# Starting the next unit's forward transforms inside the last feed-forward product group

**Profile.** The page is one execution under the profiler, slowest core; times in us unless marked ns, Lnnn a source line. Parts: engine busy times, 40 slices in busy tenths (PEclk is TensorE's granted clock), DMA queues, the critical chain, the costliest instruction groups (busy, mean ns, idle before and its releaser), DMA issues.

```text
span 1375.1 us, 24172 instructions
## 1 busy us (share of the span) xinstructions
PE 1243.0 (90%) x6464; PEld 1029.9 (75%) x6464; DVE 1095.1 (80%) x3556; ACT 981.1 (71%) x1762; POOL 822.6 (60%) x774
## 2 busy tenths in 40 slices
PE   3459999999999999999999999999999999999998
PEld 2347778778777878877787887778787777878886
DVE  6788887888788778788778878878887887888752
ACT  6777777877776776777777777777777777877630
POOL 2646567567556656655765765666575566667530
PEclk7669999999999999999999999999999999999999
DMA  6221111111111110111111011111101111111000
GB/s 208 92 79 54 62 62 54 48 39 46 62 61 62 38 62 23 61 62 61 62 38 62 23 61 62 61 54 46 52 33 61 62 61 50 51 38 47 32 31 31
DMA packets 29498, 77.53 MB, mean 56 GB/s; under 512 B 4320, under 2 KB 4448, under 8 KB 29408
## 3 DMA queue, kind: packets, MB, share of 16 engines
q1 hardware_dynamic: 29408, 76.69, 16.3%
HBM read 59.90 MB, written 16.78 MB: 56 GB/s over the span
## 4 chain that ended last, share of the span: by engine, by line
DVE 39%; PE 35%; issue 15%; ACT 9%; DVEq 1%; DMA 0%; SPq 0%; POOL 0%; ACTq 0%; POOLq 0%
PE bank L348 10%; PE bank L350 10%; PE bank L349 10%; DVE rest L701 5%; DVE rest L711 4%; DVE w L716 3%; DVE top L696 3%; DVE ninth L708 3%; DVE next L705 3%; DVE t_lo L797 3%; PE bank L467 3%; ACT wo_s L489 2%; ACT qs L489 2%; DVE stats L687 2%; DVE act_in L728 1%
## 5 line engine op out<-in xcount | busy, mean ns | idle before, releaser
L348 PE MATMUL bank<-aw_hi,t_hi 128*128 128x288 f32 (+1 forms) x768 | 252.8, 329 | 1.1 <-DVE t_lo L797 1.1
L350 PE MATMUL bank<-aw_hi,t_lo 128*128 128x288 f32 (+1 forms) x768 | 252.9, 329 | 0.0
L349 PE MATMUL bank<-aw_lo,t_hi 128*128 128x288 f32 (+1 forms) x768 | 252.7, 329 | 0.0
L650 POOL TENSOR_TENSOR qs<-qs,ke_i 128x512 f32<-128x512 f32 x64 | 82.6, 1291 | 283.1 <-ACT ke_i L554 283.1
L348 PE MATMUL bank<-bt_hi,t_hi 128*128 128x512 f32 x512 | 202.8, 396 | 1.2 <-DVE t_lo L797 1.1
L350 PE MATMUL bank<-bt_hi,t_lo 128*128 128x512 f32 x512 | 202.9, 396 | 0.0
L349 PE MATMUL bank<-bt_lo,t_hi 128*128 128x512 f32 x512 | 202.8, 396 | 0.0
L348 PEld LDWEIGHTS bank<-aw_hi,t_hi 128*128 128x128 f32 x768 | 144.9, 189 | 14.0 <-issue 1.3
L349 PEld LDWEIGHTS bank<-aw_lo,t_hi 128*128 128x128 f32 x768 | 144.9, 189 | 12.8
L350 PEld LDWEIGHTS bank<-aw_hi,t_lo 128*128 128x128 f32 x768 | 145.0, 189 | 11.5
L583 ACT ACTIVATE w<-bank,neg_max 128x128 f32<-128x128 f32 x256 | 73.0, 368 | 89.1 <-DVE rest L701 89.1
(11 more groups left out here) (114 smaller groups left out, 3522.2 us busy)
## 6 DMA issues: line engine op xcount, KB each, us to landing
xa<-x SPq DMA_DIRECT2D x32, 512.0 KB, 3.3
c<-ctx SPq DMA_DIRECT2D x64, 256.0 KB, 3.7
res<-x SPq DMA_DIRECT2D x32, 512.0 KB, 4.1
out<-y SPq DMA_DIRECT2D x32, 512.0 KB, 3.0
y<-b_t SPq DMA_DIRECT2D x10, 256.0 KB, 3.1
res<-a_t SPq DMA_DIRECT2D x6, 256.0 KB, 4.0
y<-a_t SPq DMA_DIRECT2D x5, 256.0 KB, 3.5
act_in<-a_t SPq DMA_DIRECT2D x5, 256.0 KB, 4.4
```

The costliest lines, as they stand in the source:

```text
L348: nc.tensor.matmul(dst, st[0], mv_[0], start=start, stop=False)
L349: nc.tensor.matmul(dst, st[0], mv_[1], start=False, stop=False)
L350: return nc.tensor.matmul(dst, st[1], mv_[0], start=False, stop=stop)
L650: tt(qs[:, :], qs[:, :], ke_i[:, s, :], ALU.mult).then_inc(q_terms, 1)
```

**Starting point.**

| What | us |
|---|---|
| median of 3 runs | 1377.38 (1376.52 to 1378.04) |
| profiled execution, span | 1375.1 |
| TensorE busy | 1243.0 (90%) |
| VectorE busy | 1095.1 (80%) |
| ScalarE busy | 981.1 (71%) |
| GpSimd busy | 822.6 (60%) |

**Reference program.**

```python
q, k, v = heads(layernorm(x)), heads(ctx), heads(ctx)
corr = ifft(fft(q) * conj(fft(k))).real          # over the 128 positions
w, idx = top_k(corr, 9); w = softmax(w)
out = sum_i w[i] * v[min(idx[i] + pos, L - 1)]
x = x + out
xf = layernorm(x)
top_vals, top_idx = top_k(xf @ Wr.T, 16)         # of 64 experts
G = scatter(softmax(top_vals))
h = einsum('nd,krd->nkr', xf, A)                 # 64 x 16 columns
x = x + 2.0 * einsum('nkr,kdr->nd', h * G, B)
```

**Patch.** KE and Q of unit u + 1 are issued by TensorE before the fifth of the eight chunks of h group 0 (s = 0), or before the seventh of the eight chunks of the second y half (s = 1), instead of after the group; without a feed-forward product they stay at the end. ScalarE makes ke_i's two copies right after ke_r's.

```diff
-            def h_group(g, j):
+            def h_group(g, j, unit_after=None):
                 lo, hi = GROUPS[g]
                 for c in range(NC):
+                    if g == 0 and c == 4 and unit_after is not None:
+                        start_unit(unit_after)
...
-            def y_half(h, j):
+            def y_half(h, j, unit_after=None):
                 for c in range(NC):
+                    if h == 1 and c == 6 and unit_after is not None:
+                        start_unit(unit_after)
...
-                        h_group(0, j)
+                        h_group(0, j, u + 1 if att else None)
...
-                        y_half(1, j)
-                    if att and (s == 0 or more):
+                        y_half(1, j, u + 1 if att and more else None)
+                    if att and (s == 0 or more) and not ffn:
                         start_unit(u + 1)
...
                         copy(ke_r[HALF:L, s, :], P_KE[0:HALF, :]).then_inc(ke_r_out, 1)
+                        after(act, e_terms, u - 1)
+                        copy(ke_i[0:HALF, s, :], P_KE[HALF:L, :])
+                        nc.scalar.activation(ke_i[HALF:L, s, :], P_KE[HALF:L, :], ACT.Copy, scale=sign[HALF:L, :])\
+                            .then_inc(ke_i_out, 1)
...
                         swapped(qs, P_Q).then_inc(q_swapped, 1)
 
-                        after(act, e_terms, u - 1)
-                        copy(ke_i[0:HALF, s, :], P_KE[HALF:L, :])
-                        nc.scalar.activation(ke_i[HALF:L, s, :], P_KE[HALF:L, :], ACT.Copy, scale=sign[HALF:L, :])\
-                            .then_inc(ke_i_out, 1)
```

**Effect.** The edit cost 0.73% of the run time.

The kernel after takes 1386.71 us (1385.92 to 1388.66), the kernel before in the same comparison 1376.95 us (1376.02 to 1378.04): ratio 1.0073, 95% interval 1.0059 to 1.0088. It is 9.8 us slower, where 21 us less had been forecast. The profiled execution has a span of 1386.8 us, 11.7 us over the one of before.

What follows compares the result with a forecast made beforehand. The prediction took TensorE as nearly full, about 41 us a middle row, losing mostly its wait for w behind VectorE's chain. 1377.4 - 30 (y) + 8 (h) was given as about 1356 us, range 1336 to 1387.

Steps and rivals of the forecast that it cites:

- The forecast price of the h step: Beside the h group: KE waits for the exponentials and h ends later; estimated +0.25 us a row, +8 us.
- earlier gates: On VectorE, beside the h group: they pay back part of h ending 1.4 us later or more; included in +0.25 us a row.
- TensorE can follow: In the y unit: zo_lo ends 1.2 us earlier, VectorE's 1.06 us hold-up goes, TensorE gains about 1.0 us a row, -30 us.
- The rival that was named: GpSimd's shift doesn't free VectorE; stalled h delays gating, transposes and t_lo 1.0 us in 30 rows: about 1407 us; slower 0.24.
- GpSimd's shift: Beside the y group: GpSimd's chain from we to zo_lo should start about 1.2 us earlier and free VectorE.
- The sum as written: Whole kernel: 1377.4 us, less 30 for the y unit, plus 8 for the h group, given as about 1356 us.

**Why the prediction was wrong.**

**The main cause of the slowdown.** KE and Q, 1.4 us of TensorE, now stand in front of h's last four chunks. VectorE gates h's 512 columns only when its last product is done, 0.80 us after the weights are ready, and behind that stand the gated h's transposes, the statistics and the low parts that TensorE's next products wait for. TensorE's part of the change alone made the kernel 34 us slower (1411.7 us); without its h half, with KE and Q moved only in y, it took 1377.5 us, as before; and the whole change with only Q's 0.7 us put back behind h took 1369.4 us, 17 us less, though KE still came right behind the exponentials. It is Q's move in h that turns a gain of 8 us into a loss of 10.

**The sum hid that the two parts need each other.** ScalarE's earlier ke_i alone cost 18 us (1395.2 us), since with KE at the end of a unit its copies hold up wt_hi, the copy of w's transposes. Together the parts cost 9.8 us: ke_i early lets VectorE reach its maxima in time, so TensorE no longer idles 1.7 us at KE for late exponentials in every other row. The forecast price of the h step, 0.25 us a row, came out at 0.27 (19.28 to 19.55 on average), but not by the forecast mechanism, so that the two agree is luck in part: earlier gates were to pay some of it back, yet the gating waits for h in every row. Even rows lost 0.89 us (18.66 to 19.55), and odd rows, which had been the slower ones, gained 0.35 (19.90 to 19.55).

**The step that failed: "TensorE can follow".** The forecast took 1.0 us a row off the y unit, because GpSimd's zo_lo would stop holding VectorE up. Up to there the mechanism was right: in the y units the masked sum went from 1.35 to 0.29 us, and w's transposes start 1.1 us sooner after the correlations. The Trainium skill says as much in "SBUF — State Buffer", section "Who interferes with whom": "A DVE instruction with two SBUF inputs contends with a GpSimd instruction that reads SBUF". The trace agrees: the sum and zo_lo each read two tensors of SBUF, and the sum's 1.35 us ended 0.16 us behind GpSimd's zo_lo.

But the step from y to h took 20.99 us on average after and 21.04 before. The forecast had not followed ScalarE's queue past that point. In the kernel before, ScalarE was idle when w's transposes ended and copied them at once as wt_hi:

```profile
669.91 0.60 ACT L489 ACTIVATE wt_hi<-bank 128x512 fp32r<-128x512 f32 x1 [1.21 <-PE bank L414]
```

After the change it runs without a gap through exponentials, the normalisation of act_in, four copies of KO and ke_r, and the moved ke_i copies, 1.3 us, come on top, ahead of wt_hi, whose input was done 1.7 us before. TensorE's wait moved from w to wt_lo, which follows wt_hi: between 200 and 1300 us, 45.4 us of waits for w became none, and 6.1 us of waits for wt_lo became 24.9. With the ke_i copies of the row's first unit cut to an eighth of their columns, which leaves out most of ke_i, the kernel took 1376.4 us, 10 us less. With them back in their old place at the start of a row the step from y to h did shrink, to 20.30 us, but the time returned in the h unit, where VectorE was late again (1393.9 us in all). ScalarE's work up to the swap of we is a chain of its own, and the one reordering within it that was run didn't shorten it.

**What the forecast left out: the first rows.** Of 11.7 us between the two profiled executions, 5.9 us are lost in the first four rows. There TensorE's part alone lost 3.5 us and ScalarE's part alone 1.3. In the first two rows, which have no feed-forward product, the ke_i copies cost time: in the second row TensorE's wait for wt_lo grew from 0.85 to 2.44 us. The four kernels that make ke_i early in both units take 93.7 to 95.6 us from the first to the fifth correlation product, the three that make it late 92.0 to 92.8. TensorE's granted clock there differs from run to run (0.7, 0.6 and 0.6 of full speed in the first three fortieths of the span before; 0.9, 0.7 and 0.6 after), and these rows were not changed by themselves in any run, so how much of the 5.9 us belongs to the copies stays open.

**The rival that was named** priced a late h group at 1.0 us a row if GpSimd's shift freed nothing, about 1407 us. TensorE's part alone, in which GpSimd's chain starts no earlier, comes close to that price: 1411.7 us, 1.09 us a row (41.41 against 40.32), in odd rows with TensorE's 1.7 us at KE besides the late gating. The sum as written, 1377.4 - 30 + 8, is 1355.4 and not 1356; nothing hangs on that.

**What to carry to other kernels.**

Filling one engine's wait moves the end of whatever stands behind the filling: ask who consumes the group that is split, and whether its consumer was idle or waiting. When a wait at one engine is forecast to vanish, follow the next releaser through the in-order queue of every engine it passes, here ScalarE's, before booking the gain. And test the parts of a change one by one: here 34 us and 18 us of loss make 10 us together, while taking back one move, Q's in the h group, makes a gain of 8 us.

**What the runs showed of the hardware that was not expected.**

Once per turn of the loop, every second row, VectorE's first instruction behind the loop's end, wt_lo, starts late although its input is done. In the kernel before it came 1.2 to 1.5 us behind wt_hi in each of 12 turns, in one of them after 1.47 us of idle time for which the profile names no releaser; with the narrow ke_i copies it came 0.75 to 1.04 us behind. It hides gains in those rows: 0.74 us were saved in one kind of row and 0.04 us in the other. What delays it no run shows.
